# Chunked linear attention and feed-forward: the carried state as one full identity matmul, the epsilon on GpSimd

### What does this kernel compute?

```python
def layer(x, W_q, W_k, W_v, W_o, W_r, W_kf, W_vf, mu_r, mu_k):      # x: 16 x 1024 x 256, float32
    # linear attention, 16 heads of 16, causal; phi = elu + 1, chunked
    h = layernorm(x)                                                 # (h - mean) / sqrt(var + 1e-5)
    q, k, v = phi(h @ W_q.T), phi(h @ W_k.T), h @ W_v.T
    KV_cum = cumsum(k^T v per chunk);  K_cum = cumsum(sum k per chunk)
    inter, z_inter = q @ KV_cum[chunk - 1], q @ K_cum[chunk - 1]     # the carried state
    attn = (q @ k^T) * tril                                          # within a chunk
    y = (inter + attn @ v) / clip(z_inter + attn.sum(-1), 1e-6)
    x = x + y @ W_o.T
    # feed-forward with time shift
    h = layernorm(x)
    xr, xk = mix(mu_r, h, h_prev), mix(mu_k, h, h_prev)
    return x + sigmoid(xr @ W_r.T) * (relu(xk @ W_kf.T)**2 @ W_vf.T)
```

### Which lines change?

ScalarE copies the last chunk's 2 x 17 columns of `ps_kv` (before masking) into `carry` after each tile that has a successor in its sequence, and one matmul of 128x128 identity against `carry`, repeated over the four chunks, takes the place of the four strips. TensorE's wait for that copy stands at the head of `state_products`. The addition of epsilon to the variance moves from VectorE to GpSimd, ahead of the power.

```diff
+        carry = sb("carry", [P, KB, 1, VW])
+        def carried(n):
+            return (n + 1) % SEQ_TILES != 0
+        def carries(n):
+            return n + 1 - (n + 1) // SEQ_TILES
...
-            def rstd(m, ve, out, done, signal):
-                pool.wait_ge(done, m + 1)
+            def rstd(m, mv, ve, out, done, summed, signal):
+                pool.wait_ge(done, TILES * (m + 1))
+                g.tensor_scalar(ve[:, :], mv[:, :, 1], LN_EPS, None, ALU.add).then_inc(summed, 1)
+                pool.wait_ge(summed, m + 1)
                 g.tensor_tensor(out[:, :], ve[:, :], minus_half[:, :], ALU.pow).then_inc(signal, 1)
...
             for t in range(TILES):
+                pool.wait_ge(mv2_ready, TILES * LAST + 1 + t)
+                g.tensor_scalar(ve2[:, t:t + 1], mv2[:, t, 1:2], LN_EPS, None, ALU.add).then_inc(ve2_ready, 1)
                 pool.wait_ge(ve2_ready, LAST + 1 + t)
...
+            def keep_carry(m, t):
+                n = TILES * m + t
+                if carried(n):
+                    act.wait_ge(state_ready, n + 1)
+                    a.activation(carry[:, :, 0], ps_kv.rearrange("p b (c w) -> p b c w", c=CHUNKS)[:, :, CHUNKS - 1],
+                                 ACT.Copy).then_inc(carry_ready, 1)
...
             for i in range(MACROS):
                 raw(i, ps_q, q_relu, q_exp, pe_q, phi_q_ready, q_raw_ready)
+                if i >= 1:
+                    keep_carry(i - 1, 1)
...
                 values_for_pairs(i, (2,))
+                keep_carry(i, 0)
                 if i >= 1:
                     keep_x2T(i - 1)
                 values_for_pairs(i, (3,))
...
             def moments(...):            # and in residual1_last
-                dve.wait_ge(mv_sem, 2 * (m + 1))
-                v.tensor_scalar(ve[:, :], mv[:, :, 1], LN_EPS, None, ALU.add).then_inc(ve_sem, 1)
...
             def state_products(m, t):
                 if n >= 1:
                     pe.wait_ge(state_ready, n)
+                if n >= 1 and carried(n - 1):
+                    pe.wait_ge(carry_ready, carries(n - 1))
...
                 if not fresh:
-                    before = state[:, (n - 1) % STATES, :, CHUNKS - 1]
-                    for g in range(SLOTS):
-                        last = mm(ps_kv[32 * g:32 * g + 32].rearrange("p b (c w) -> p b c w", c=CHUNKS),
-                                  ident[:, 32 * g:32 * g + 32],
-                                  before[:, :, g * VW:(g + 1) * VW].unsqueeze(2).to_broadcast([P, KB, CHUNKS, VW]),
-                                  start=False, stop=True, skip_group_check=True)
+                    last = mm(ps_kv.rearrange("p b (c w) -> p b c w", c=CHUNKS), ident[:, :],
+                              carry[:, :, :, :].to_broadcast([P, KB, CHUNKS, VW]),
+                              start=False, stop=True, skip_group_check=True)
```

More of the change, by code:

```diff
@@ L221, in build @@
         k_par_ready = sem("k_par_ready")
+        carry_ready = sem("carry_ready")
         q_raw_ready = sem("q_raw_ready")
@@ L356, in _ @@
             pool.wait_ge(const_ready, CONSTS)
-            rstd(0, ve1, rstd1, ve1_ready, rstd1_ready)
+            rstd(0, mv1, ve1, rstd1, mv1_ready, ve1_ready, rstd1_ready)
             for i in range(MACROS):
@@ L360, in _ @@
                 if i + 1 < MACROS:
-                    rstd(i + 1, ve1, rstd1, ve1_ready, rstd1_ready)
+                    rstd(i + 1, mv1, ve1, rstd1, mv1_ready, ve1_ready, rstd1_ready)
                 if i >= 1:
-                    rstd(i - 1, ve2, rstd2, ve2_ready, rstd2_ready)
+                    rstd(i - 1, mv2, ve2, rstd2, mv2_ready, ve2_ready, rstd2_ready)
                 if i == 0:
@@ L646, in statistics, with moments @@
                     v.bn_stats(stats[:, t], src[:, t]).then_inc(signal, 1)
-            def moments(m, stats, mv, ve, stats_sem, mv_sem, ve_sem):
+            def moments(m, stats, mv, stats_sem, mv_sem):
                 dve.wait_ge(stats_sem, 2 * (m + 1))
@@ L660, in statistics1 @@
                 statistics(x_sb[:, m % 4], stats1, stats1_ready)
-                moments(m, stats1, mv1, ve1, stats1_ready, mv1_ready, ve1_ready)
+                moments(m, stats1, mv1, stats1_ready, mv1_ready)
             def normal1(m):
@@ L744, in statistics2 @@
                 statistics(x2[:, m % 2], stats2, stats2_ready)
-                moments(m, stats2, mv2, ve2, stats2_ready, mv2_ready, ve2_ready)
+                moments(m, stats2, mv2, stats2_ready, mv2_ready)
             def normal2(m):
@@ L842, in residual1_last @@
                 v.bn_aggr(mv2[:, t], stats2[:, t]).then_inc(mv2_ready, 1)
-                dve.wait_ge(mv2_ready, TILES * LAST + 1 + t)
-                v.tensor_scalar(ve2[:, t:t + 1], mv2[:, t, 1:2], LN_EPS, None, ALU.add).then_inc(ve2_ready, 1)
             def normal2_last(t):
```

### Where does the old version spend its time?

One profiled execution on the slowest core, in us unless ns is written; L12 is line 12 of the kernel. 1 busy time (PEld: TensorE's weight loads), 2 busy tenths in 40 slices (PEclk: granted clock), 3 DMA queues, 4 the chain that ended last, 5 costly groups with the idle time before them and its releaser, 6 DMA issues.

```text
span 174.8 us, 7583 instructions; the slowest of 8 cores (171.8 to 174.8 us)
## 1 busy us (share of the span) xinstructions
PE 162.5 (93%) x3260; PEld 145.4 (83%) x3260; DVE 140.8 (81%) x381; ACT 123.4 (71%) x301; POOL 32.3 (19%) x38
## 2 busy tenths in 40 slices
PE   5689987898999999999999999999999999999892
PEld 5579876787899889988998899878998999767691
DVE  5557577798986998899889988898799976889863
ACT  8627999697469957897589866974699479724350
POOL 5104122301060105110421023100601040100200
PEclk9978999999999999999999999999999999999999
DMA  4791000001000000030003000300010001001011
GB/s 132 195 273 60 4 6 4 2 13 55 4 0 4 4 4 6 0 124 4 4 2 124 4 4 0 118 11 0 4 56 11 6 0 41 28 4 57 3 56 67
DMA packets 6849, 6.52 MB, mean 37 GB/s; under 512 B 928, under 2 KB 6816, under 8 KB 6816
## 3 DMA queue, kind: packets, MB, share of 16 engines
q1 hardware_dynamic: 6816, 6.03, 11.7%
HBM read 3.93 MB, written 2.10 MB: 35 GB/s over the span
## 4 chain that ended last, share of the span: by engine, by line
PE 73%; issue 9%; DVE 8%; DMA 5%; POOL 3%; SPq 1%; POOLq 0%; ACT 0%
PE bank L995 20%; PE bank L1004 12%; PE bank_scores L1109 6%; PE bank_y L1145 6%; PE bank_y L1133 5%; DMA w_nat<-in_L_attn_W_v_dram 5%; PE bank_kv L1081 4%; PE bank_y L1004 4%; PE bank L1174 3%; POOL rstd L336 2%; PE bank L1034 2%; PE bank L1064 1%; PE bank_kv L1087 1%; PE bank L1155 1%; DVE stats L646 1%
## 5 line engine op out<-in xcount | busy, mean ns | idle before, releaser
L443 ACT ACTIVATE v_pair<-bank 32x128 f32<-32x128 f32 x128 | 35.0, 274 | 2.9
L343 POOL TENSOR_TENSOR q_par<-phi_q,par_mask 128x1024 f32<-128x1024 f32 x8 | 15.1, 1894 | 66.6 <-DVE phi_q L683 66.6
L336 POOL TENSOR_TENSOR rstd<-ve,minus_half 128x2 f32<-128x2 f32 x15 | 12.6, 843 | 48.4 <-DVE ve L655 48.3
L436 ACT ACTIVATE v_state<-bank 32x512 f32<-32x512 f32 (+3 forms) x32 | 16.1, 576 | 0.1
L995 PE MATMUL bank<-xT_hi,w_hi 128*128 128x256 f32 x64 | 14.8, 314 | 0.6 <-DVE xT_lo L675 0.6
L1109 PE MATMUL bank_scores<-q_par,phi_k 32*32 32x64 f32 x1024 | 13.9, 222 | 0.1
L1109 PEld LDWEIGHTS bank_scores<-q_par,phi_k 32*32 32x32 f32 x1024 | 11.2, 103 | 2.8 <-issue 1.8
L995 PE MATMUL bank<-xT_lo,w_hi 128*128 128x256 f32 x64 | 13.4, 293 | 0.0
L693 DVE TENSOR_TENSOR probs<-bank_scores,causal 128x512 f32<-128x512 f32 x16 | 11.0, 689 | 3.0 <-PE bank_scores L1109 3.0
L995 PE MATMUL bank<-xT_hi,w_lo 128*128 128x256 f32 x64 | 13.3, 291 | 0.0
L995 PEld LDWEIGHTS bank<-xT_hi,w_hi 128*128 128x128 f32 x64 | 10.2, 198 | 2.7 <-issue 1.3
(11 more groups left out here) (195 smaller groups left out, 442.8 us busy)
## 6 DMA issues: line engine op xcount, KB each, us to landing
x_sb<-in_L_attn_x_dram SPq DMA_DIRECT2D x8, 256.0 KB, 4.7
out_dram<-out_sb SPq DMA_DIRECT2D x7, 256.0 KB, 2.2
w_nat<-in_L_attn_W_q_dram SPq DMA_DIRECT2D x1, 256.0 KB, 3.5
w_nat<-in_L_attn_W_k_dram SPq DMA_DIRECT2D x1, 256.0 KB, 7.0
w_nat<-in_L_attn_W_v_dram SPq DMA_DIRECT2D x1, 256.0 KB, 7.9
w_nat<-in_L_attn_W_o_dram SPq DMA_DIRECT2D x1, 256.0 KB, 8.5
w_nat<-in_L_ffn_W_r_dram SPq DMA_DIRECT2D x1, 256.0 KB, 8.7
w_nat<-in_L_ffn_W_k_dram SPq DMA_DIRECT2D x1, 256.0 KB, 8.9
```

The costliest lines, as they stand in the source:

```text
L336: g.tensor_tensor(out[:, :], ve[:, :], minus_half[:, :], ALU.pow).then_inc(signal, 1)
L343: g.tensor_tensor(q_par[:, m % 2].rearrange("p b g r q -> p (b g) r q"), phi_q[:, :, :].rearrange("p b (g q) -> p (b g) q", q=CHUNK).unsqu ...
L436: a.activation(v_state[rows, m % 2, :, c, :, 0:DH], heads[rows], ACT.Copy).then_inc(v_ready, 1)
L443: a.activation(v_pair[key_rows(slot, c), m % 2, c].rearrange("p t b r s w -> p (t b) r s w")[:, :, :, slot, 0:DH], pairs[c * CHUNK:(c + 1) ...
```

### How fast was the old version?

| what | before |
|---|---|
| time, median of 3 | 176.02 us (175.7 to 188.91) |
| profiled execution, its time and its span | 176.85 us, 174.8 us |
| span of the 8 cores | 171.8 to 174.8 us |
| TensorE busy | 162.5 us, 93% |
| VectorE busy | 140.8 us, 81% |
| ScalarE busy | 123.4 us, 71% |
| GpSimd busy | 32.3 us, 19% |
| chain that ended last, on TensorE | 73% |
| granted TensorE clock, 12 to 14 us | 0.50 |

### Faster or slower?

The kernel now needs 1.3% more time.

| what | before | after |
|---|---|---|
| time, median | 176.15 us | 178.25 us (177.65 to 178.96) |
| ratio after / before | | 1.0129, 95% interval 1.0078 to 1.0181 |
| profiled execution, its time and the span of its slowest core | 176.85, 174.8 us | 177.65, 175.9 us |
| span, median of 8 cores | 172.6 us | 175.1 us |
| TensorE / VectorE / ScalarE / GpSimd busy | 162.5 / 140.8 / 123.4 / 32.3 us | 163.1 / 137.9 / 125.1 / 36.2 us |

The kernel is slower by 1.3%, clear of noise and within 2%. TensorE's busy share is 93% in both, so the page's first part hides the loss. One of the four runs of the kernel before (188.91 us) was a slow one; the ratio leaves it out, and the other three have a median of 176.02 us.

A forecast was written before the change was run, and what follows sets the result against it. It took TensorE to bound the kernel (busy 93% of the span, 73% of the chain of waits). Terms 1.7 + 0.7 + 0.4 = 2.8 us, with some chance of a clock loss, gave about 179.2 us, range 177.2 to 181.8.

The forecast's parts named there:

- The wait: First macro: TensorE's second-tile state products wait for ScalarE's carry copy, which stands behind chunk 2's value copies; +1.7 us.
- The clock: TensorE behind the new gap in the first macro: some chance its clock falls to 0.50; in full about 1.2 us more.
- The epsilon on GpSimd: The add ahead of GpSimd's power starts it some 0.1 us later, and xn2's transposes wait; +0.7 us over seven macros.
- The last macro: At the kernel's end: value copies 0.25 us later, and the two single-tile powers; about +0.4 us.
- The matmuls: Carry matmuls on TensorE: one full 128x128 identity matmul of 136 columns needs the strips' same four passes; counted 0.
- The case for 181.5 us: First-macro clock loss in full, about 1.2 us more, and GpSimd add 0.3 us; slower by over 2% given 0.43.

### Why was the prediction right, and which of its terms were off?

The prediction was 179.2 us, made of a wait in the first macro, a longer way through GpSimd, a little at the end, nothing for the matmuls, and a small allowance for the clock. Measured were 178.25 us, against 176.15 before.

**The main cause of the slowdown is TensorE's wait for the carry copy in the first macro, 2.2 us long, with the lower clock behind it.** ScalarE works in program order and had four value copies, each about 0.27 us, and the rounding of the next x ahead of the copy, while the state had been there for 2.5 us. With that one copy moved ahead of them in the first macro alone, and all else of the change kept, the kernel took 175.59 us in place of 178.25, level with the kernel before (ratio 0.998, 0.9939 to 1.0022).

- **The wait (predicted +1.7 us): right.** It was read from two rows, the end of the fourth value copy and the start of the next queries. From the second scores of the first macro to the first transposes of the second layernorm it took 18.53 us before and 20.33 us on the core whose clock stayed full; less 0.12 us for the epsilon that is 1.68 us. The copy itself took 0.20 us where 0.25 was taken. TensorE waited 2.2 us for the copies in the whole kernel, so the later macros have no such wait, as was forecast.
- **The clock (named as a chance; about 0.4 us of its full price of 1.2 put in the likeliest time): this step is the one that was mis-sized.** It was the rule and not a risk: seven of eight cores went to a granted clock of 0.50 for some 3 us behind the wait. With the same wait filled by twelve useless matmuls the clock stayed at 1.00 on all cores, that stretch took 1.28 us less and the kernel 1.45 us less (176.80 us). The trace before showed the same on its slowest core, where the clock fell to 0.50 at 11 us, behind 0.66 us of work in the 2 us from 8 to 10 while TensorE waited for weights. The Trainium skill, in "TensorE: Matmul & The Clock Gate", Part 1, has it that the half-rate clock is the default state and that activity releases it, and that the point of change differs between runs of one kernel. The runs agree: 0.50 behind the gap, one core of eight that kept its full clock with the same gap of 2.22 us, and that core's mean clock was 1.00 in two of the four timed runs of the kernel after and 0.98 to 0.99 in the other two.
- **The epsilon on GpSimd (predicted +0.7 us over seven macros): right, a little small.** In the row read, the add took 0.22 us and the power started 0.11 us later relative to the variance. With the epsilon back on VectorE and the rest kept, each macro took 18.32 us in place of 18.44, 0.85 us over seven, and the kernel 177.30 us. VectorE's 3 us of work less brought nothing, since it waits for GpSimd just there (0.56 us in place of 0.20).
- **The last macro (predicted +0.4 us): wrong.** From the last transposes of the loop to the last matmuls the kernel after took 19.01 us, and 18.93 with the epsilon on VectorE: 0.08 us. The copy of the carry was thought to push the value copies back by 0.25 us. It fell into 0.61 us in which ScalarE waited for TensorE's transposes anyway, and the value copies began and ended no later relative to them.
- **The matmuls (predicted 0): right for the array, but the pauses were missed.** The eight strip records start in two groups of four, each within 0.02 us and 0.12 us apart, so four run side by side, and they stand in the chain with 0.23 us; the full matmul stands there with 0.43 us, but the full-width matmuls that follow take 1.42 and not 1.60 us. The Trainium skill, "TensorEngine Tiling (Array Packing)", Available Configurations, gives 128x32 as four independent tiles, and the trace agrees. Not foreseen was that pauses of TensorE in the kernel before, up to 1.1 us between the strips on single cores and 0.3 to 0.4 us in one block of score matmuls on five of eight, would go. With the full matmul alone (carry copied early, epsilon on VectorE) the kernel took 175.16 us, a ratio to the kernel before of 0.996 (0.9927 to 0.9993).

So the terms are, by distances within a core: +1.68 us wait, +1.28 us clock, +0.93 us epsilon, and about -0.9 us from the exchange of the matmuls, if that is taken as what is left of the difference from start to end (median 151.25 against 148.29 us from the second scores to the last matmuls, +2.96). With the full matmul alone that distance was 147.43 us, 0.86 below the kernel before, which bears it out. The time rose by 2.1 to 2.2 us only. The time goes by the slowest core, and before the change single cores were late by their own pauses or weights; this was not taken apart further. The right total thus owes something to errors that cancelled: about 0.9 us too little for the clock, 0.3 too much for the end, and nothing for the exchange of the matmuls, which gave back some 0.9. The case for 181.5 us does not follow from its own terms either: with the clock loss in full and 0.1 us more per macro for the add the sum is 180.7 us.

### What carries over to other kernels?

When a new wait is put on the bottleneck engine, look for the producer's place in its own program order in the first round too, where the engines have not yet spread out: a copy of 0.2 us for which TensorE did not wait in seven rounds cost 1.7 us in one. Then count what follows an idle TensorE: the stretch behind a gap of 2.2 us cost 1.3 us more, and either a copy placed earlier or matmuls without use in the gap gave it back. An operation moved from a busy engine to an idle one can make a chain longer (here by 0.12 us a macro), and relieves nothing if the busy engine waits at the end of that chain. And before a small gain is put down to a new form of instruction, see whether the old kernel had pauses on some cores only.

### What did the hardware show that was not expected?

- Pauses of TensorE with no engine as releaser ("issue"): in the kernel before and in the one with the strips put back, some cores lose 0.4 to 1.1 us between strip matmuls of one certain tile, and some 0.3 to 0.4 us in one block of scores, while all kernels with one full matmul (84 fewer TensorE matmul records of 3260) have steps within 0.1 us of each other on all cores.
- The pauses go with the transfers of instructions to the core (a queue of its own, 26 packets of 16 KB in the kernel before). In the two kernels with strips, the last packet had landed 0.3 to 1.0 us before the strips on the cores that paused by 0.4 us or more, and 1.2 to 2.0 us before them on the others; before the scores it was 0.3 to 0.7 against 0.9 to 1.2 us. That points to instructions that come late, and away from the form of the matmul: the 84 records less shift what is due when a packet lands. This is not shown, as no run moved the packets alone, and in the kernels with the full matmul packets land as close to these places without a pause.
- The power of 128x2 on GpSimd took 0.84 us on average before and 0.71 after the change, with the same shape; why was not looked into.
- A gap of one and the same length (2.22 us) halved the clock on seven of eight cores in one kernel and on five of eight in another, for stretches that cost 1.1 to 1.4 us each.
